# A fused layernorm, linear attention and mixture-of-experts kernel: its first loads, first casts and first products in another order

### What is the reference?

```python
# x: (2, 4096, 512); all float32
xn = layernorm(x)                                   # no gain, no bias, eps 1e-5
# linear attention, 16 heads of 32
q, k, v = split(xn @ W_qkv + b_qkv, 3)              # (2, 16, 4096, 32) each
q, k = relu(q), relu(k)
q_cos, q_sin, k_cos, k_sin = q*cos_w, q*sin_w, k*cos_w, k*sin_w      # by position
context = q_cos @ (k_cos.T @ v) + q_sin @ (k_sin.T @ v)
norm = q_cos . k_cos.sum(positions) + q_sin . k_sin.sum(positions)
attn = (context / (norm + 1e-4)) @ W_out + b_out
# experts choose tokens: 8 experts, 1024 tokens each per batch
probs = softmax(xn @ choice_w.T)
G, I = top_k(probs.T, 1024)
ffn = scatter_add(I, G * (silu(xn[I] @ w1[e]) @ w2[e]))
out = x + attn + ffn
```

### What does the change do?

The semaphores' first raises move from SyncE to the engine that raises each later. The first half of x goes in two loads of one row tile each. Half of the pieces of the weights q, v and k is issued by ScalarE's queue, once the second tile of x is in; k's weights go ahead of the table and of the biases of k and v, and two small late loads go behind the output weights. q's bias has its own semaphore. The norm of the second half, the casts and the subtractions are interleaved in another order. TensorE makes all four quarters of q for the first 256 tokens, turning the other 256 in between, and then all four for the rest.

```diff
--- before.py
+++ after.py
@@ -52,10 +52,12 @@
 BITS = 30
 PAIRS, PW = H // 2, 2 * HD
 VW = P + HPG
-CON_LOADS = 3
+CON_LOADS = 2
 HALF = D // 2
 Q, K, V, O = range(4)
 AHEAD, DMA_AHEAD = 1, 16
+X_BANKS = (0, 1, 2, 7)
+FIRST_Q = (5, 6, 3, 4)
 XN_TILES = B * NBLK * TPB
 RES = 2
 BASE = BLK
@@ -261,6 +263,7 @@
             first_pay = sb("first_pay", [P, NT, 16], BF16)
 
         ident_in, table_in, bits_in, con_in, bo_in = sem("ident_in"), sem("table_in"), sem("bits_in"), sem("con_in"), sem("bo_in")
+        x_first, bq_in = sem("x_first"), sem("bq_in")
         w_in = [sem(f"w{part}_in") for part in "qkvo"]
         ch_perm_ready = sem("ch_perm_ready")
         ch_in, ch_turned, ch_hi_ready = sem("ch_in"), sem("ch_turned"), sem("ch_hi_ready")
@@ -314,11 +317,6 @@
         @block.sync
         def _(sp):
 
-            for signal in (mm_done, kv_done, vv_ready, q_read, k_read, v_read, lg_read, o_raw, otr_done, out_done, fin, list_pe, idx_ready,
-                           silu_done, h_ready, down_done, y_ready):
-                sp.sem_inc(signal, AHEAD)
-            sp.sem_inc(prob_stored, DMA_AHEAD)
-            sp.sem_inc(wo_free, NBLK // 2 - 1)
             def store_normed(j, s, made=None):
                 sp.wait_ge(xn_ready, j * TPB + (2 * s + 2 if made is None else made))
                 sp.dma_start(normed[bass.ds(j * BLK + 2 * s * P, 2 * P), :].rearrange("(t p) d -> p t d", p=P),
@@ -339,29 +337,29 @@
                 if part == O:
                     sp.dma_start(raw_weights(part), w_out.rearrange("(k p) d -> p k d", p=P)).then_inc(w_in[part], 16)
                     return
-                for i in range(HPG):
+                for i in range(HPG // 2):
                     sp.dma_start(raw_weights(part)[i * HD:(i + 1) * HD, :, :],
                                  w_qkv[i * P:(i + 1) * P, part * D:(part + 1) * D].rearrange("(k j) d -> j k d", j=HD)
                                  ).then_inc(w_in[part], 16)
 
 
-            load_x(0, 0)
+            for tt, landed in ((0, x_first), (1, x_in[0])):
+                sp.dma_start(x_half[0][:, tt, :], xf[tt * P:(tt + 1) * P, :]).then_inc(landed, 16)
             load_x(0, 1)
             sp.dma_start(ident, consts[:, C_IDENT:C_BLOCK]).then_inc(ident_in, 16)
             sp.dma_start(ch_rows, choice_w[:, :]).then_inc(ch_in, 16)
             load_weights(Q)
-            sp.dma_start(con[:, C_BLOCK:C_END], consts[:, C_BLOCK:C_END]).then_inc(table_in, 16)
             load_weights(V)
             with nc.allow_non_contiguous_dma("small transposed load"):
-                sp.dma_start(bq[:, :], b_qkv[0:D].rearrange("(m p) -> p m", p=P)).then_inc(con_in, 16)
+                sp.dma_start(bq[:, :], b_qkv[0:D].rearrange("(m p) -> p m", p=P)).then_inc(bq_in, 16)
+            load_weights(K)
+            sp.dma_start(con[:, C_BLOCK:C_END], consts[:, C_BLOCK:C_END]).then_inc(table_in, 16)
+            sp.dma_start(bk[:, :], b_qkv[D:2 * D].rearrange("(a d) -> a d", a=1).to_broadcast([P, D])).then_inc(con_in, 16)
             sp.dma_start(bv[:, :, 0:P], b_qkv[2 * D:3 * D].rearrange("(a g c) -> a g c", a=1, g=G).to_broadcast([P, G, P])
                          ).then_inc(con_in, 16)
-            sp.dma_start(bk[:, :], b_qkv[D:2 * D].rearrange("(a d) -> a d", a=1).to_broadcast([P, D])).then_inc(con_in, 16)
-            load_weights(K)
+            sp.sem_inc(prob_stored, DMA_AHEAD)
             store_normed(0, 0)
             store_normed(0, 1)
-            sp.dma_start(bit[:, :], bits).then_inc(bits_in, 16)
-            sp.dma_start(bo[:, :], b_out.rearrange("(a d) -> a d", a=1).to_broadcast([P, D])).then_inc(bo_in, 16)
             def load_w1(e):
                 for i in range(HPG):
                     sp.dma_start(w1_raw[i * HD:(i + 1) * HD, :, :],
@@ -388,6 +386,8 @@
                     next_x(1, 0)
                     next_x(1, 1)
                     load_weights(O)
+                    sp.dma_start(bit[:, :], bits).then_inc(bits_in, 16)
+                    sp.dma_start(bo[:, :], b_out.rearrange("(a d) -> a d", a=1).to_broadcast([P, D])).then_inc(bo_in, 16)
                 for s in range(2):
                     store_normed(n + 1, s)
                     next_x(n + 2, s)
@@ -439,6 +439,7 @@
         @block.gpsimd
         def _(pool):
 
+            pool.sem_inc(wo_free, NBLK // 2 - 1)
             nc.gpsimd.memset(bv[:, :, P:VW], 1.0)
             pool.wait_ge(ch_in, 16)
             nc.gpsimd.tensor_copy(ch_perm.rearrange("e (k i j) -> e i k j", k=KD, i=HPG),
@@ -617,29 +618,41 @@
                 if t in (20, 24, 28, 32):
                     rows_hi(0, (t - 20) // 4)
 
+            for signal in (q_read, v_read, lg_read, fin, silu_done, y_ready):
+                act.sem_inc(signal, AHEAD)
+            def load_weights(part):
+                for i in range(HPG // 2, HPG):
+                    nc.scalar.dma_start(raw_weights(part)[i * HD:(i + 1) * HD, :, :],
+                                        w_qkv[i * P:(i + 1) * P, part * D:(part + 1) * D].rearrange("(k j) d -> j k d", j=HD)
+                                        ).then_inc(w_in[part], 16)
+
+            act.wait_ge(x_in[0], 16)
+            load_weights(Q)
+            load_weights(V)
             sqrt(0, 0)
-            sqrt(0, 1)
+            load_weights(K)
             def q_weights(m):
                 sl = slice(m * P, (m + 1) * P)
                 nc.scalar.copy(wq_hi[:, :, sl], raw_weights(Q)[:, :, sl]).then_inc(w_hi_ready, 1)
 
+            turned_hi(0, 0, None, X_BANKS[0])
             act.wait_ge(w_in[Q], HPG * 16)
             q_weights(0)
-            turned_hi(0, 0, None, 4)
-            turned_hi(0, 1, None, 5)
+            turned_hi(0, 1, None, X_BANKS[1])
+            q_weights(1)
             act.wait_ge(ch_turned, 1)
             nc.scalar.copy(wq_hi[:, :, 3 * D:3 * D + E], ch).then_inc(ch_hi_ready, 1)
-            q_weights(1)
-            turned_hi(0, 2, None, 6)
-            turned_hi(0, 3, None, 7)
+            sqrt(0, 1)
             q_weights(2)
             q_weights(3)
+            turned_hi(0, 2, None, X_BANKS[2])
+            turned_hi(0, 3, None, X_BANKS[3])
             def kv_weights(part):
                 act.wait_ge(w_in[part], HPG * 16)
                 nc.scalar.copy(wq_hi[:, :, part * D:(part + 1) * D], raw_weights(part)).then_inc(w_hi_ready, 1)
 
             kv_weights(V)
-            act.wait_ge(con_in, CON_LOADS * 16)
+            act.wait_ge(bq_in, 16)
             for b in range(B):
                 def q_out(n, i, m, bank, products):
                     act.wait_ge(mm_done, AHEAD + n * 12 + products)
@@ -683,12 +696,14 @@
 
                 def first_block(n):
                     q_out(n, 0, 0, 5, 1)
-                    q_out(n, 0, 1, 6, 2)
                     if n == 0:
                         kv_weights(K)
-                    q_out(n, 0, 2, 5, 3)
+                    q_out(n, 0, 1, 6, 2)
+                    q_out(n, 0, 2, FIRST_Q[2] if n == 0 else 5, 3)
                     q_out(n, 0, 3, 4, 4)
                     sqrt(n + 1, 0)
+                    if n == 0:
+                        act.wait_ge(table_in, 16)
                     for t in range(TPB):
                         v_copy(n, t, t, 2 * t + 5)
                         if t == TPB - 1:
@@ -808,10 +823,15 @@
 
             def norm_stats(j, s):
 
-                src = x_half[s]
                 dve.wait_ge(x_in[s], (j + 1) * 16)
                 for tt in range(2):
-                    me.did(nc.vector.bn_stats(stats[:, tt, :], src[:, tt, :]))
+                    tile_stats(s, tt)
+                half_stats(s)
+
+            def tile_stats(s, tt):
+                me.did(nc.vector.bn_stats(stats[:, tt, :], x_half[s][:, tt, :]))
+
+            def half_stats(s):
                 me.wait()
                 apart(dve)
                 for tt in range(2):
@@ -973,26 +993,37 @@
                 elif t in (24, 26, 28, 30):
                     w1_low((t - 24) // 2, (t - 24) // 2 + 1)
 
-            norm_half(0, 0, 0, False)
-            norm_half(0, 1, 0, False)
+            for signal in (vv_ready, k_read, o_raw, idx_ready, h_ready):
+                dve.sem_inc(signal, AHEAD)
             def q_weights(m):
                 dve.wait_ge(w_hi_ready, m + 1)
                 sl = slice(m * P, (m + 1) * P)
                 nc.vector.tensor_tensor(wq_lo[:, :, sl], raw_weights(Q)[:, :, sl], wq_hi[:, :, sl].bitcast(F32),
                                         ALU.subtract).then_inc(w_ready, 1)
 
+            dve.wait_ge(x_first, 16)
+            tile_stats(0, 0)
+            dve.wait_ge(x_in[0], 16)
+            tile_stats(0, 1)
+            half_stats(0)
+            norm_rows(0, 0, 0, False)
+            dve.wait_ge(x_in[1], 16)
+            tile_stats(1, 0)
+            tile_stats(1, 1)
+            turned_lo(0, 0, X_BANKS[0])
             q_weights(0)
-            turned_lo(0, 0, 4)
-            turned_lo(0, 1, 5)
+            turned_lo(0, 1, X_BANKS[1])
+            half_stats(1)
```

(59 more changed lines are left out.)

### What does the profiler show before the change?

How to read it: one execution, slowest core, us unless ns; L and a number is a source line. 1 busy time by engine, 2 the same in 40 slices (tenths; PEclk the granted TensorE clock), 3 DMA queues, 4 the chain that set the end, 5 groups by cost and what they waited for, 6 DMA issues and landing times.

```text
span 2616.3 us, 34669 instructions
## 1 busy us (share of the span) xinstructions
PE 2425.1 (93%) x12544; PEld 2032.5 (78%) x12544; DVE 1341.6 (51%) x2654; ACT 831.6 (32%) x1458; POOL 1074.0 (41%) x959
## 2 busy tenths in 40 slices
PE   8999999999999988988988889889889898898888
PEld 7998988898998877766877677777767786786667
DVE  7777776777777872443343434334335245244241
ACT  4544544444455531222221222122113122122111
POOL 0100144100004664654555555555555465465441
PEclk9999999999999999999999999999999998999989
DMA  7555434455534452232232224224224223322112
GB/s 200 153 149 128 91 55 68 90 154 148 131 74 80 70 127 59 49 74 65 48 75 72 35 44 109 41 37 107 44 41 102 44 49 69 68 50 43 34 34 32
DMA packets 125947, 205.38 MB, mean 79 GB/s; under 512 B 28264, under 2 KB 53480, under 8 KB 125552
## 3 DMA queue, kind: packets, MB, share of 16 engines
q0 software_dynamic: 57088, 118.02, 24.8%
q1 hardware_dynamic: 68720, 85.42, 11.0%
HBM read 119.22 MB, written 100.93 MB: 84 GB/s over the span
## 4 chain that ended last, share of the span: by engine, by line
PE 83%; another core or an unknown queue 9%; DVE 4%; issue 3%; ACT 1%; DMA 0%; POOLq 0%; POOL 0%; SPq 0%; DVEq 0%; ACTq 0%
PE ps L1358 27%; PE ps L1360 26%; PE ps L1359 26%; PE ps L1451 2%; PE ps L1588 1%; DVE h_lo L1325 1%; DVE one_lo L910 1%; DVE h_hi L1323 1%; PE ps L1385 1%; DVE w_lo L1329 1%; ACT hf L776 0%; PE ps L1374 0%; PE ps L1536 0%; DMA xo<-in_L_attn_x_dram 0%
## 5 line engine op out<-in xcount | busy, mean ns | idle before, releaser
L464 POOL DMA_INDIRECT rows<-normed_rows,idx_row x512 | 534.4, 1044 | 156.3 <-issue 156.3
L1358 PE MATMUL ps<-w_hi,h_hi 128*128 128x512 f32 x1024 | 421.8, 412 | 113.0 <-DVE h_lo L1325 101.4
L574 POOL DMA_INDIRECT out_dram<-y,idx x128 | 229.6, 1794 | 603.0 <-ACT y L796 602.2
L1323 DVE CAST h_hi<-hf 128x512 fp32r<-128x512 f32 x256 | 111.1, 434 | 645.8 <-ACT hf L776 401.5
L1358 PE MATMUL ps<-xi_hi,w_hi 128*128 128x512 f32 x1024 | 410.0, 400 | 17.5 <-issue 14.0
L1359 PE MATMUL ps<-w_lo,h_hi 128*128 128x512 f32 x1024 | 415.1, 405 | 6.8 <-issue 6.8
L1360 PE MATMUL ps<-w_hi,h_lo 128*128 128x512 f32 x1024 | 412.6, 403 | 6.5 <-issue 6.4
L1359 PE MATMUL ps<-xi_lo,w_hi 128*128 128x512 f32 x1024 | 405.1, 396 | 0.8 <-issue 0.7
L1360 PE MATMUL ps<-xi_hi,w_lo 128*128 128x512 f32 x1024 | 403.4, 394 | 1.1 <-issue 0.8
L776 ACT ACTIVATE hf<-ps 128x512 f32<-128x512 f32 x256 | 152.9, 598 | 772.7 <-PE ps L1360 450.1
L1358 PEld LDWEIGHTS ps<-w_hi,h_hi 128*128 128x128 f32 x1024 | 202.1, 197 | 166.1 <-DVE h_lo L1325 108.6
(11 more groups left out here) (176 smaller groups left out, 4112.5 us busy)
## 6 DMA issues: line engine op xcount, KB each, us to landing
xo<-in_L_attn_x_dram SPq DMA_DIRECT2D x32, 512.0 KB, 4.4
normed_rows<-xo SPq DMA_DIRECT2D x32, 512.0 KB, 4.4
out_dram<-bo POOLq DMA_DIRECT2D x16, 1024.0 KB, 9.3
out_dram<-xo POOLq DMA_DIRECT2D x64, 256.0 KB, 3.8
w_raw<-in_L_ffn_w_dram SPq DMA_DIRECT2D x32, 512.0 KB
w_raw<-in_L_ffn_w_dram SPq DMA_DIRECT2D x8, 2048.0 KB, 9.1
xn<-normed_rows SPq DMA_DIRECT2D x96, 128.0 KB, 2.4
rows<-normed_rows,idx_row POOLq DMA_INDIRECT x512
```

The costliest lines, as they stand in the source:

```text
L464: nc.gpsimd.indirect_dma_start(rows[:, tt, a, :], None, pieces[:, :], bass.IndirectOffsetOnAxis(ap=idx_row[:, b, tile, a:a + 1], axis=0)). ...
L574: nc.gpsimd.indirect_dma_start(of[:, :], bass.IndirectOffsetOnAxis(ap=idx[:, u * TPB + tt:u * TPB + tt + 1], axis=0), y[:, tt, :], None, c ...
L1323: me.did(nc.vector.tensor_copy(h_hi[:, m, :], hf[:, m % 2, :]))
L1358: nc.tensor.matmul(dst, a_hi, b_hi, start=start, stop=False, skip_group_check=True)
```

### How long did it take before?

| | |
|---|---|
| time, median of 3 runs | 2608.15 us (2605.42 to 2609.63) |
| the profiled execution, its own time | 2618.09 us |
| its span in the profile | 2616.3 us |
| busy: TensorE (PE) / its weight loads (PEld) | 2425.1 us (93%) / 2032.5 us (78%) |
| busy: VectorE (DVE) / ScalarE (ACT) / GpSimd (POOL) | 1341.6 us (51%) / 831.6 us (32%) / 1074.0 us (41%) |
| DMA | 205.38 MB, mean 79 GB/s |

### What happened to the run time?

Slower: a run takes 1.3% more time than it did.

| | before | after |
|---|---|---|
| time, median | 2605.65 us (10 runs, 2581.69 to 2609.86) | 2638.99 us (9 runs, 2616.73 to 2651.44) |
| ratio | | 1.0132, 95% interval 1.0097 to 1.0166 |
| the profiled execution, its own time / its span | 2618.09 / 2616.3 us | 2627.43 / 2625.6 us |
| matmuls of TensorE (PE) | 12544 | 12580 |

The change makes the kernel slower by 33 us (25 to 43 us by the interval); 2605.4 us were predicted. Executions of one kernel scatter by 10 us and more either way, so the two profiles, 9 us apart, show where time is lost better than how much in all. Two places stand out.

The account below looks back on a forecast made before the run. TensorE was taken to bound the kernel after its first product (83% of the last chain). Gains of 1.1 + 1.4 - 0.3 us, plus up to 1 us, made about 2.8 us off 2608.15: 2605.4 us, range 2601.5 to 2609.5.

Parts of the forecast that it names:

- Nothing else in the change has a large lever: Whole kernel: apart from the gain at the start before TensorE's first product, no part of the change moves the time much.
- The prediction's sum: Start of the kernel: 1.1 + 1.4 - 0.3 = 2.2 us, plus up to 1 us, about 2.8 us off.
- charged 0.3 us: q's products at the start: four half-width products keep the columns and double the weight loads, an estimated cost of 0.3 us.
- The weights landing about 1.1 us earlier, near 11.2 us: Start: semaphore raises moved off SyncE start the loads about 1.1 us earlier, and q's weights land about as much earlier.
- the new queue as a matter of shared DMA engines: Loads at the start: two queues share the same engines, so V's weights or the table could land between transfers needed first.
- the up to 1 us counted for the earlier first row tile: Start: the first row tile coming earlier was to gain up to 1 us on top of the 2.2 us.
- An estimated 2 us from landing to the first product, instead of 3.4 us: Start: after q's weights land only a cast, a subtraction and one tile's split remain, gaining 1.4 us.
- What the start gains reaches the end nearly whole: From the first product to the end: TensorE has work without a gap, so time gained at the start is kept.
- The strongest way to the slower side: First v or k: TensorE stalls about 5 us behind V's weights or the table, giving 2610.5 us; no separate chance given.

### Why was the prediction wrong?

The main cause of the slowdown, 2605.65 to 2638.99 us, is not in the start at all: it is the place of TensorE's loop over the experts in the blocks in which its instructions are fetched. The changed kernel has 76 more TensorE instructions ahead of that loop. By the place of the pause, the loop's first product is then the last one of a block, and at each of the 7 returns TensorE stands still for about 3 us until the next block is there: 20.6 us in the trace. Putting 76 idle instructions into the kernel before, and nothing else, made the pauses and 2637.25 us; 40 made neither (2608.06 us); with 60 the pause came after nine products and cost 1.3 us; and 40 more in the changed kernel, which move the loop's head past the block's end, took the pauses away and left 2615.24 us. In that last layout the loop is not even fetched again in its later passes: the expert stage has 7 packets of the instruction queue instead of 70.

- **"Nothing else in the change has a large lever."** This is the step that failed most. The prediction's sum counted work and waits and took the program's place in memory for free; the 36 doubled weight loads and products were charged 0.3 us for running, and their effect by being there was 20 us, 1100 us later. The Trainium skill states the rule (Runtime: NRT & Kernel Launch, section "Instruction fetch mechanics"): the next block is fetched while the current one runs, and a taken branch to a target that isn't at hand has to wait for a fetch. The trace agrees that a return can have to wait for a fetch, and differs in two points: the loop's first product did run at once, and the pause came behind it, or behind the ninth with 60 idle instructions in the kernel before; and in the layout with 7 packets the seven returns brought no fetch at all.
- **The weights landing about 1.1 us earlier, near 11.2 us.** Wrong in sign. The loads do start 1.14 us earlier and the first statistics 2.32 us, but q's weights released their cast at 15.58 us instead of 12.30 us. Half of their pieces wait for a row tile to land and are issued by ScalarE from 4.91 us on. With all pieces issued by SyncE again, and 40 idle instructions at TensorE's head, the cast came at 13.01 us and the first product at 15.10 us; with the same 40 and both issuing engines they came at 14.80 and 16.89 us. Even so the weights were not earlier than before: an earlier issue did not buy an earlier landing. The Trainium skill says of this (DMA: Bandwidth & Descriptors, section "Issuing engines are not separate DMA queues") that transfers issued by several engines interleave on the same DMA engines and save issue time only. By that, the trace agrees: from 12 to 16 us, while q's weights are awaited, the DMA engines are full with two queues (a DMA share of 1.11 in the windows view) as they are with one (1.05 from 12 to 14 us).
- **ScalarE's own work.** The prediction had the new queue as a matter of shared DMA engines. It missed that ScalarE issues before it computes: its table load moved from 0.75 to 7.06 us and the first square root from 7.51 to 8.35 us, although its input was ready earlier. Without those issues the root started at 5.50 us. So the up to 1 us counted for the earlier first row tile did not come: the first rows were turned at 10.27 us instead of 9.43 us.
- **An estimated 2 us from landing to the first product, instead of 3.4 us.** Right: 15.58 to 17.66 us is 2.1 us.
- **What the start gains reaches the end nearly whole.** The start lost 1.96 us, and it grew: 4.3 us at the expert stage's first product. TensorE ran its first products at half pace, 0.21 instead of 0.12 us each, for 5.2 us instead of 2.05 us. Half of the difference, an estimated 1.6 us, is lost by that, and 1.96 + 1.6 makes 3.6 of the 4.3 us. The kernel before had 0.38 us of idle TensorE ahead of its first product, the changed one 4.93 us; no run shows that this is why the pace rose later.
- **The strongest way to the slower side**, a stall at the first v or k because another transfer lands between: it did not happen; from 20 to 50 us TensorE was busy for all 30.00 us. The sign of that sentence was right and its mechanism was not.

The 20.6 and 4.3 us of the traces make 25 us, beside 33 us between the medians (25 to 43 us by the interval). The two profiled executions themselves are only 9 us apart: in the expert stage TensorE waited 29.8 us less for other engines in the changed kernel's (82.2 instead of 112.0 us), of which no run tells how much is scatter. So what the pauses cost is read from the medians: 30 us where 76 idle instructions made them, 24 us where 40 took them away. Why the 30 us are more than the 21.1 us of the pauses in that kernel's trace stays open.

### What carries over to other kernels?

Code added ahead of a hardware loop moves the loop: look at the first products after each return for a pause that ended by "issue", and if there is one, shift the loop by some idle instructions where the engine waits anyway (40 cost nothing that was seen here, 76 outlasted the wait), before judging the change that brought them. An engine that computes early should not issue transfers ahead of that work. And an edit to the order of a start is worth what its last landing is worth, so trace which transfer that is after the change, not before it.

### What did the runs show of the hardware?

- Whether TensorE's loop over the experts, 836 matmuls and as many weight loads a pass, is fetched anew in each pass depends on where it stands. In the kernel before and in the changed one it is: 70 packets of 16 KB in the expert stage, 9 of them between 1000 and 1200 us in the changed kernel. In the changed kernel with 40 idle instructions more it is fetched once: 7 packets, the last of them ahead of the first return.
- Covering a fetch at the return takes some products: in the kernel before with 60 idle instructions nine of them (2.1 us) ran before the pause and 1.3 us were still lost; with 40 idle instructions no step between products was over 0.5 us.
- The time between a block's landing and the first product from it isn't small: 1.2 to 1.6 us from the end of the packet, at all 21 returns of the changed kernel and of the kernel before with 76 and with 60 idle instructions.
- The granted clock column of the changed kernel has 1.00 from 18 to 22 us, where products of 256 columns start 0.21 us apart, half of the pace of 0.12 us after 24 us; there the pace, not the column, has to be read.
